# The gates' products of x made ahead of the recurrence and kept in DRAM

**Profile.** How to read it: one execution, slowest core, us unless ns; L and a number is a source line. 1 busy time by engine, 2 the same in 40 slices (tenths; PEclk the granted TensorE clock), 3 DMA queues, 4 the chain that set the end, 5 groups by cost and what they waited for, 6 DMA issues and landing times.

```text
span 442.2 us, 14647 instructions
## 1 busy us (share of the span) xinstructions
PE 366.5 (83%) x5523; PEld 321.8 (73%) x5523; DVE 321.5 (73%) x1283; ACT 216.3 (49%) x628; POOL 148.0 (33%) x238
## 2 busy tenths in 40 slices
PE   3766765777767798999998799999987998999991
PEld 2545554556655687999987689988976988999991
DVE  6588777897887488777689887688788644654483
ACT  2243435745766455666653456654645442444430
POOL 5010010012663002720573066274003736700561
PEclk9999999995955699999999999999999998999996
DMA  5572480091104012552443233334313525644221
GB/s 157 187 208 87 135 202 2 15 285 36 38 34 110 2 26 64 113 94 67 90 80 80 55 103 98 75 83 102 84 44 62 150 66 105 145 102 73 62 73 54
DMA packets 79901, 40.36 MB, mean 91 GB/s; under 512 B 36915, under 2 KB 76503, under 8 KB 79834
## 3 DMA queue, kind: packets, MB, share of 16 engines
q1 hardware_dynamic: 75706, 31.04, 29.5%
q0 software_dynamic: 3840, 7.87, 6.4%
q10 hardware_dynamic: 288, 0.52, 0.4%
HBM read 11.37 MB, written 19.66 MB: 70 GB/s over the span
## 4 chain that ended last, share of the span: by engine, by line
PE 47%; DVE 29%; ACT 9%; issue 8%; DMA 3%; POOL 3%; POOLq 0%; DVEq 0%; ACTq 0%
PE gate_ps L1001 7%; PE z_ps L1097 5%; PE z_ps L1100 5%; PE z_ps L1104 5%; PE z_ps L1101 5%; PE eo_ps L1135 5%; PE eo_ps L1131 4%; PE eo_ps L1132 4%; DVE h_lo L880 4%; ACT tanh_c L604 4%; DVE uv L919 4%; DVE gates L922 3%; PE gate_ps L961 3%; DVE h_a L927 3%; ACT gates L595 3%
## 5 line engine op out<-in xcount | busy, mean ns | idle before, releaser
L880 DVE SCALAR_TENSOR_TENSOR h_lo<-z_ps,h_hi 128x512 f16<-128x512 f32 x136 | 93.2, 686 | 37.1 <-ACT h_hi L583 36.1
L583 ACT ACTIVATE h_hi<-z_ps 128x512 f16<-128x512 f32 x136 | 80.4, 591 | 62.4 <-PE z_ps L1104 60.8
L1100 PE MATMUL z_ps<-x_parts,w 128*128 128x128 f16 x544 | 101.5, 223 | 0.0
L1104 PE MATMUL z_ps<-x_parts,w 128*128 128x128 f16 x544 | 101.1, 223 | 0.0
L1101 PE MATMUL z_ps<-x_parts,w 128*128 128x128 f16 x544 | 101.1, 223 | 0.0
L1131 PE MATMUL eo_ps<-w,h_hi 128*128 (+1 forms) x544 | 100.9, 222 | 0.0
L1135 PE MATMUL eo_ps<-w,h_lo 128*128 (+1 forms) x544 | 100.7, 222 | 0.2 <-issue 0.2
L1132 PE MATMUL eo_ps<-w,h_hi 128*128 (+1 forms) x544 | 100.6, 221 | 0.0
L1001 PEld LDWEIGHTS gate_ps<-h_a,wh_parts 128*128 128x128 f16 x1016 | 40.7, 100 | 61.7 <-DVE h_a L927 59.8
L1001 PE MATMUL gate_ps<-h_a,wh_parts 128*128 128x32 f16 x1016 | 47.4, 182 | 44.7 <-DVE h_a L927 44.4
L546 POOL DMA_INDIRECT x_sorted<-x_row,place x60 | 59.5, 991 | 56.1 <-DVE place L863 40.0
(11 more groups left out here) (185 smaller groups left out, 696.2 us busy)
## 6 DMA issues: line engine op xcount, KB each, us to landing
eo_sorted<-taken SPq DMA_DIRECT2D x19, 256.0 KB
x_sorted<-zeros SPq DMA_DIRECT2D x3, 1472.0 KB, 8.2
x_all<-in_x_dram SPq DMA_DIRECT2D x32, 64.0 KB
w_raw<-in_L_ffn_ew_dram SPq DMA_DIRECT2D x2, 1024.0 KB, 7.8
x_rows<-x_row SPq DMA_DIRECT2D x8, 256.0 KB, 2.7
out_dram<-x_all SPq DMA_DIRECT2D x32, 64.0 KB
x_sorted<-zeros SPq DMA_DIRECT2D x1, 1216.0 KB, 12.2
hs<-in_L_ffn_ew_dram SPq DMA_DIRECT2D x4, 256.0 KB, 4.1
```

What stands on the lines that cost most here:

```text
L583: nc.scalar.activation(h_hi[u % H_SLOTS][:, :], z_ps[u % Z_SLOTS][:, :], ACT.Relu).then_inc(s_relu, 1)
L880: nc.vector.scalar_tensor_tensor(h_lo[u % H_SLOTS][:, :], z_ps[u % Z_SLOTS][:, :], 0.0, h_hi[u % H_SLOTS][:, :], ALU.max, ALU.subtract).th ...
L1100: nc.tensor.matmul(out_k, w1[0][k][:, e, :], parts[:, 0, cols], start=False, stop=False, skip_group_check=True)
L1104: last = nc.tensor.matmul(out_k, w1[1][k][:, e, :], parts[:, 0, cols], start=False, stop=(k == KT - 1), skip_group_check=True)
```

**Old kernel.**

| | before |
|---|---|
| median of 3 runs | 443.63 us |
| profiled execution | 444.35 us (span 442.2 us) |
| TensorE busy | 366.5 us (83%) |
| VectorE busy | 321.5 us (73%) |
| ScalarE busy | 216.3 us (49%) |
| 256 matmul records of x's products (L961) | 68.5 us, 360 ns each |
| gate activations (L595), one a step, by stretch | 0 to 20 us: 4; 20 to 60: 20; 60 to 100: 16; 100 to 140: 14; 140 to 180: 15; 180 to 220: 18; 220 to 260: 14; 260 to 320: 26; 320 to 340: 6 |
| DMA moved | 40.36 MB |

**Reference program.**

```python
xW = jnp.einsum('ntd,dk->tnk', x, Wx) + b          # N=32, T=128, D=128, 4 gates
def step(carry, xw_t):
    prev_h, prev_c = carry
    a = xw_t + prev_h @ Wh
    ...
    next_c = f * prev_c + i * g
    next_h = o * jnp.tanh(next_c)
    return ((next_h, next_c), next_h)
_, hs = jax.lax.scan(step, (h0, c0), xW)
# normed = rms norm of hs; shared = relu(normed @ sw1 + sb1) @ sw2 + sb2
# routed = the two best of 8 experts of each token, weighted
x = x + shared + routed
```

**Patch.** Groups 0 and 1 get their products of x before and in step 0. For groups 2 to 25 TensorE turns x in step g, makes the bias and the four products in a row in step g + 1, in a bank of eo_ps, and ScalarE copies them to SBUF in step g + 2; groups 26 to 31 are done likewise from step 47 on. Groups 2 and 3 stay in SBUF; the other 28 are stored in DRAM (256 KB each, two stages) and loaded again (two buffers). In each fourth step ScalarE copies a group's products from SBUF into its gates' bank. The loads of w2, the biases and x's groups from 16 on are issued in steps 4 to 21. The cut diff:

```diff
-def turns_x(s):
-    g = s // GS + 2
-    return g if s % GS == 3 and g < G else None
-def primes(s):
+FIRST_EARLY, FIRST_PAUSE = 2, 26
+PAUSE = 47
+STAGES, RING = 2, 2
+def early_step(g):
+    return g if g < FIRST_PAUSE else PAUSE + g - FIRST_PAUSE
+def early_product(s):
+    return early_turn(s - 1)
+def early_take(s):
+    return early_turn(s - 2)
+def kept(g):
+    return g < FIRST_EARLY + RING
+def fills_bank(s):
     g = s // GS + 1
-    return (g, s % GS) if g < G else None
+    return g if s % GS == 2 and FIRST_EARLY <= g < G else None
+def fetch_step(g):
+    return max(GS * (g - 1 - RING) + 3, early_step(g) + 4)
...
+            def later_loads(s):
+                if 4 <= s < 8:
+                    if s == 4:
+                        load_w2(SHARED)
+                    load_w2(2 * (s - 4))
+                    load_w2(2 * (s - 4) + 1)
+                if 8 <= s < 12:
+                    load_group(16 + 2 * (s - 8), 5)
+                    load_group(17 + 2 * (s - 8), 5)
+                if 12 <= s < 18:
+                    (load_b2 if s % 2 else load_b1)((s - 12) // 2)
+                if 18 <= s < 22:
+                    load_group(24 + 2 * (s - 18), 6)
+                    load_group(25 + 2 * (s - 18), 6)
             for s in range(PLAN.end):
+                g = early_take(s)
+                if g is not None and not kept(g):
+                    sp.wait_ge(s_early_taken, g - FIRST_EARLY + 1)
+                    sp.dma_start(x_part[g], stage[g % STAGES][:, :]).then_inc(s_stage[g % STAGES], 16)
+                for g in range(FIRST_EARLY + RING, G):
+                    if fetch_step(g) == s:
...
+                        sp.wait_ge(s_bank, g - RING - FIRST_EARLY + 1)
+                        sp.dma_start(ring[g % RING][:, :], x_part[g]).then_inc(s_ring[g % RING], 16)
+                later_loads(s)
...
+                g = early_take(s)
+                if g is not None:
+                    act.wait_ge(s_early, g - FIRST_EARLY + 1)
+                    if kept(g):
+                        into = ring[g % RING]
+                    else:
+                        into = stage[g % STAGES]
...
+                        wait(act, s_stage[g % STAGES], 16 * staged_before(g % STAGES, g))
+                    nc.scalar.copy(into[:, :], eo_ps[g % 2][:, :]).then_inc(s_early_taken, 1)
+                g = early_turn(s)
+                if g is not None:
+                    act.wait_ge(s_early_turned, g - FIRST_EARLY + 1)
+                    wait(act, s_early, g - FIRST_EARLY - 1)
+                    nc.scalar.copy(x_t[g % 2][:, :], z_ps[0][:, 0:128]).then_inc(s_early_x, 1)
...
-                g = turns_x(s)
+                g = fills_bank(s)
                 if g is not None:
...
+                    act.wait_ge(s_gates_act, GS * (g - 1))
+                    nc.scalar.copy(gate_ps[g % 2][:, :], ring[g % RING][:, :]).then_inc(s_bank, 1)
...
+            def early(s):
...
+                g = early_turn(s)
+                if g is not None:
...
+                    nc.tensor.transpose(z_ps[0][:, 0:128], x_all[:, g, :], ident[:, :]).then_inc(s_early_turned, 1)
+                g = early_product(s)
+                if g is not None:
...
+                    wait(pe, s_early_taken, g - FIRST_EARLY - 1)
+                    start_bank(eo_ps[g % 2])
+                    pe.wait_ge(s_early_x, g - FIRST_EARLY + 1)
+                    add_x(eo_ps[g % 2], g).then_inc(s_early, 1)
...
-                if turns_x(s) is not None:
-                    turn_x(turns_x(s))
+                early(s)
...
-                if has_step(s) and primes(s) is not None:
...
-                    add_x(g, k)
```

More of the change, by code:

```diff
@@ L185, with units_before @@
 PLAN = Plan()
+def units_before(s):
+    return sum(at < s for at in PLAN.unit_at)
 def has_step(s):
@@ L194, in turns_rows, with early_turn @@
     return s // GS - 1 if s % GS == 0 and 0 < s <= T else None
-def turns_x(s):
-    g = s // GS + 2
-    return g if s % GS == 3 and g < G else None
-def primes(s):
+FIRST_EARLY, FIRST_PAUSE = 2, 26
[3 more added lines that the diff above has]
+    return g if g < FIRST_PAUSE else PAUSE + g - FIRST_PAUSE
+def early_turn(s):
+    found = [g for g in range(FIRST_EARLY, G) if early_step(g) == s]
+    return found[0] if found else None
+def early_product(s):
[5 more added lines that the diff above has]
+def fills_bank(s):
     g = s // GS + 1
-    return (g, s % GS) if g < G else None
+    return g if s % GS == 2 and FIRST_EARLY <= g < G else None
+def fetch_step(g):
+    return max(GS * (g - 1 - RING) + 3, early_step(g) + 4)
+assert not any(PAUSE - 1 <= s <= PAUSE + G - FIRST_PAUSE for s in PLAN.unit_at)
 class Uses:
@@ L218, in __init__ @@
                     self.order.append(("counts", c))
-            if turns_x(s) is not None:
-                self.order.append(("x", turns_x(s)))
     def of(self, name, i):
@@ L271, in adaln_ffn_kernel @@
         wx_raw, wh_raw = sb("wx_raw", [D, GATES * D]), sb("wh_raw", [D, GATES * D])
+        stage = [wx_raw, wh_raw]
+        ring = [sb(f"ring{i}", [D, GATES * D]) for i in range(RING)]
         wx, wh = sb("wx", [D, GATES * D]), sb("wh", [D, GATES * D])
@@ L370, in adaln_ffn_kernel @@
         x_rows = nc.dram_tensor("x_rows", (G * 128, 2 * D), F16, kind="Internal").ap()
+        x_part = [nc.dram_tensor(f"x_part{g}", (D, GATES * D), F32, kind="Internal").ap() for g in range(G)]
         eo_sorted = [nc.dram_tensor(f"eo_sorted{i}", (tiles(i) * 128, D), F32, kind="Internal").ap() for i in range(NC)]
@@ L382, in adaln_ffn_kernel @@
         s_gate_row, s_params, s_rw = sem("gate_bias_row"), sem("params_copied"), sem("rw_step")
+        s_early_turned, s_early_x, s_early, s_early_taken, s_bank = (sem(n) for n in (
+            "early_turned", "early_x_copied", "early_product", "early_taken", "bank_filled"))
+        s_stage = [sem(f"stage_dma{i}") for i in range(STAGES)]
+        s_ring = [sem(f"ring_dma{i}") for i in range(RING)]
         s_zero_c, s_xt01 = sem("cell_zeroed"), sem("first_x_copied")
@@ L407, in adaln_ffn_kernel, with staged_before, fetched_before @@
         ROUTE = 21
+        def staged_before(slot, g):
+            return sum(i % STAGES == slot and not kept(i) for i in range(FIRST_EARLY, g))
+        def fetched_before(slot, g):
+            return sum(i % RING == slot and not kept(i) for i in range(FIRST_EARLY, g))
         block = ctx.enter_context(nc.Block())
@@ L418, in _, with load_group @@
         def _(sp):
+            def load_group(g, i):
+                sp.dma_start(x_all[:, g, :], x[:, GS * g:GS * (g + 1), :].rearrange("n t d -> t n d")).then_inc(s_x[i], 16)
             def load_x(i):
                 for g in range(*X_BATCHES[i]):
-                    sp.dma_start(x_all[:, g, :], x[:, GS * g:GS * (g + 1), :].rearrange("n t d -> t n d")).then_inc(s_x[i], 16)
+                    load_group(g, i)
             sp.dma_start(given[0:N, :], cond).then_inc(s_given_in, 16)
@@ L436, in _, with load_w2, load_b1 @@
             load_x(3)
-            for p in range(3):
+            load_x(4)
+            sp.wait_ge(s_consts, 2)
+            def load_w2(e):
+                sp.dma_start(w2_raw(slice(e, e + 1))[:, 0, :, :],
+                             (sw2 if e == SHARED else ew2[e]).rearrange("(k p) o -> p k o", p=128)).then_inc(s_w2_in, 16)
+            def load_b1(p):
                 rows = slice(32 * p, 32 * p + KT)
@@ L440, in _, with load_b2 @@
                 sp.dma_start(b_raw[rows, SHARED, :], sb1.rearrange("(k m) -> k m", k=KT)).then_inc(s_rows_in, 16)
+            def load_b2(p):
                 row = slice(32 * p, 32 * p + 1)
@@ L443, in _ @@
                 sp.dma_start(b_raw[row, ROW_B2 + SHARED, :], sb2.rearrange("(a m) -> a m", a=1)).then_inc(s_rows_in, 16)
[L444 to L450, removed]
-            for s in range(PLAN.end):
+            def later_loads(s):
[12 more added lines that the diff above has]
+                    load_group(25 + 2 * (s - 18), 6)
+            for s in range(PLAN.end):
+                g = early_take(s)
[4 more added lines that the diff above has]
+                    if fetch_step(g) == s:
+                        sp.wait_ge(s_stage[g % STAGES], 16 * staged_before(g % STAGES, max(i + 1 for i in range(FIRST_EARLY, G) if early_step(i) + 2 <= s)))
+                        sp.wait_ge(s_bank, g - RING - FIRST_EARLY + 1)
+                        sp.dma_start(ring[g % RING][:, :], x_part[g]).then_inc(s_ring[g % RING], 16)
+                later_loads(s)
                 if s in ZERO_AT:
@@ L609, in _ @@
                     nc.scalar.mul(x_row[:, g, 0, :], misc_ps[:, 0:D], rms[:, g:g + 1]).then_inc(s_hi, 1)
+                g = early_take(s)
[5 more added lines that the diff above has]
+                        into = stage[g % STAGES]
+                        if g == FIRST_EARLY + RING:
+                            act.wait_ge(s_wx, 1)
+                            act.wait_ge(s_wh, 1)
```

(60 more changed lines are left out.)

**Outcome.** Run time went up by 2.5%.

The kernel became slower: 453.6 us (median of 4 runs, 452.07 to 454.41) against 442.12 us for the kernel before on the same chip, a ratio of 1.0249 (95% interval 1.0182 to 1.0316). The prediction had been 435 us, in a range of 425 to 445. The profiled execution took 454.41 us (span 452.3 us; before, 442.2 us).

A forecast was written before the change was run, and what follows sets the result against it. TensorE was taken to bound steps 54 to 127, with the recurrence's 2.06 us as a step's floor. Net: 443.6 - 10 - 3 + 3 + 2, about 435 us, range 425 to 445 us.

The forecast's parts named there:

- the price of the stores: Early steps: 22 stores of 256 KB must land within two steps or ScalarE waits, for perhaps 2 us.
- The strongest way to the other side: Early steps: late stores stall ScalarE 0.5 us in 24 steps, eight units lose 1 us each; 454 us (slower: chance 0.18).
- The gain in the unit steps: Steps 54 to 127, bounded by TensorE: 0.17 us a step comes back over about 60 steps, 10 us.
- The floor that the prediction set: Unit steps: a step can't fall much below an undisturbed step of the recurrence, gate to gate, 2.06 us.
- The gain around the half clock: Where the clock is 0.52: six groups' products leave the unit steps, TensorE is busier just before; some 3 us gained.
- The early engine work: Steps 2 to 27: ScalarE's two more copies a step fit, except in every fourth; 6 x 0.5 us, 3 us.

**Why the prediction was wrong.**

**The main cause.** The change lost its time in the first 29 steps, where the gates' products are stored to DRAM from two stage buffers: step 29 began 18.6 us later than before. ScalarE copies each group's products into a stage buffer, in order ahead of the next step's gates, and it can't copy before the buffer's last store has landed. With the stores, the fetches and the waits on them left out, and all of the added matmuls and copies kept, the kernel took 436.11 us and the early loss was 2.9 us. With all transfers in place, four stage buffers and fetches that wait for their own store alone (below, the mended kernel), it took 437.21 us, with an early loss of 1.7 us, and was faster than the kernel before (ratio 0.9874, 0.9819 to 0.993). So neither the engine work nor the bytes were the main cost, but the waits.

**Two waits that fed each other.** SyncE issues stores, fetches and late loads in one order. Ahead of a fetch it waited for all stores issued so far from the same stage buffer, also for the one it had issued a moment before: five such waits took 12.1 us of SyncE's time by 100 us. Behind them the next store went out late, at 37.97 us for one, landed at 42.52, and ScalarE, which wanted the buffer, stood 3.84 us; that step took 5.61 us instead of 2.06. The Trainium skill ("DMA: Bandwidth & Descriptors", in the part on the anatomy of one DMA) says that a wait on a semaphore is made on the issuing sequencer, ahead of dispatch, and not in the DMA engines; the trace agrees, as two loads and a store that were not concerned by the wait came out after it, from 36.79 to 37.97 us. With the narrow wait alone, each fetch waiting for the store of its own group, the kernel took 444.21 us and lost 9.0 us early; with four buffers alone 439.34 us, and 4.2 us early. Each edit thus takes away half of the early loss or more, and the two overlap: a late store costs only where the buffer is wanted again before it has landed.

**The step that failed: the price of the stores.** The prediction asked that a store land within two steps and put ScalarE's waits at perhaps 2 us. Measured are 12.2 us of such waits between 20 and 100 us, and 16.9 us between the early loss with two buffers and wide waits (18.6 us) and without any wait for a buffer (1.7 us). Two errors were in it. The budget isn't two steps: of the 4.1 us between two copies into one buffer the copy itself takes 0.6, which leaves 3.5 us, and with the narrow wait alone the stores on the path took 4.3 to 6.5 us although the median landing there was 3.0 and 3.1 us. By the Trainium skill's fit on the same page, which it gives for transfers that GpSimd issues (some 2.0 us fixed and the bytes at 436 GB/s), 256 KB would be 2.6 us, as an estimate; the stores here, issued by SyncE, took longer, also in the median. And the fetches' waits in SyncE's order weren't priced at all.

**The strongest way to the other side was half right.** It said that stores would queue behind the late loads and cost ScalarE 0.5 us in each of 24 steps, which with other terms gave 454 us; the measured 453.6 us came about otherwise, and that the two agree is luck. ScalarE's wait was not spread over the steps: up to step 29 single steps of 5.6, 4.8, 6.0 and 4.4 us made most of it, and ahead of the first three SyncE's wait for a fetch had held up the store. The second half, that a TensorE emptied in steps 26 to 33 would fall to the half clock and make the first eight units 1 us dearer each, cost nothing in the sum. The clock did fall: from 94 to 104 us it is 0.50, with TensorE busy 2.94 of 10 us. Step 34, the first with a unit, took 3.20 us at 0.50 instead of 2.68 us at 1.00. Yet the clock was back at 1.00 in step 37, and the kernel before was itself at 0.50 in steps 38 and 39. The four steps up to step 33 took 8.6 us, against 8.4 us before, and steps 34 to 46 took 39.6 us against 41.75.

**The gain in the unit steps was right in size.** Forecast were 10 us over some 60 steps; from step 62 to 126 the change gave 9.1 us, and 9.2 us with all waits mended. The floor that the prediction set, the recurrence's own 2.06 us, held: steps 66 to 84 took (221.88 - 179.76) / 18 = 2.34 us before and (237.38 - 200.19) / 18 = 2.07 us after. But TensorE doesn't bound all of these steps, as the prediction had it: from step 85 to 97, where VectorE does the routing and adds up the experts' results (busy 17.6 to 17.8 of 20 us before), nothing was gained (36.3 and 36.7 us). Nor are there 26 steps between 260 and 320 us, but 25, of 2.4 us and not 2.31: the counts by stretch in the table of the kernel before take an activation on a boundary twice.

**The gain around the half clock had the wrong sign.** Forecast were 3 us. The stretch from step 29 to 46 gave 1.9 us, but that from 46 to 62, where six groups' products were put into steps without units, lost 4.1 us: a net loss of 2.2 us. The pause without units alone, from step 46 to 54, lost 2.8 us, and 2.6 us without any store or fetch. Steps 48 and 49, 2.04 and 2.05 us before, took 2.84 and 2.73 us, as at the half clock (0.50 and 0.57) TensorE had no room for the products: in the mended kernel's timeline eight matmuls of one group take 1.91 us there, against 1.05 us at the full clock. Steps 46 and 50 lost 0.5 and 0.6 us in another way: there ScalarE's copy of a group's products into the gates' bank comes on top of its work on the weights and biases and stands ahead of the next gates, in step 50 at a clock of 1.00. Steps 51 to 53, with products too, but at the full clock and without that copy, took 2.03 to 2.17 us, against 2.05 before. After the pause step 54, the first with a routed unit, took 5.35 us instead of 4.10, and 3.51 us without stores and fetches: its chain runs through the loads of the first routed units, which SyncE issues behind a store and a fetch.

**The early engine work came out near its forecast by luck.** Forecast were 3 us, 0.5 us for ScalarE's copies in each fourth step, where it also scales rows; without any wait for a buffer the first 29 steps lost 1.7 us in all. But in the mended kernel the steps that scale rows hardly lost anything (steps 9, 13 and 17 took 2.10 us instead of 2.05 to 2.06), and those with the copy into a bank 0.1 us each (steps 6, 10, 14 and 18). Most of the 1.7 us lies in steps 0 and 3, 0.4 and 0.65 us longer, where TensorE makes a group's products; the eight matmuls of step 3 took 1.92 us although the clock is recorded as 1.00. Why is not shown.

In the sum, step 29 starts 18.6 us late, the stretches behind it change that by -1.9, +4.1, -9.1 and, from step 126 on, -1.5 us, and the span is 10.1 us longer. With the stores' waits at the forecast 2 us in place of 16.9, it would by this sum have been 4.8 us shorter.

**What to carry to other kernels.**

A buffer that goes out by DMA from an engine on the critical path needs as many slots as the landing time under load, not its median, divided by the time between two uses, and the engine's own write counts in it. Here that is (0.6 + 4.3 to 6.5) / 2.06, an estimate of 2.4 to 3.4 slots: with fetches that wait for their own store alone, two slots lost 9.0 us early and four 1.7 us, without a wait for a buffer (three were not run). Ahead of an issue in a shared queue wait only for what that transfer needs; every other transfer in the queue stands behind it. A change that moves work out of a full stretch should be judged stretch by stretch, by the start times of the steps: here a gain of 9 us was real and was hidden by a loss elsewhere. And a term that comes out near its forecast should still be looked for in the steps where it was put.

**What the runs showed of the hardware.**

- A store of 256 KB landed in 3.1 to 3.5 us in the median of the changed kernel and in 3.0 to 3.1 us in that of the kernel with the narrow wait, but those on the path of the latter took 4.3 to 5.0 us with loads and fetches around them, and 6.48 us behind a fill of 1,472 KB, of which SyncE's issuing took 3.47.
- The granted clock at half (0.50 from 94 to 104 us, TensorE busy 2.94 of 10 us) didn't lengthen steps that hold neither a unit nor a group's products: the shortest of them took 2.03 us, like the shortest steps at the full clock. It did lengthen those with a group's products, to 2.7 and 2.8 us at 0.57 and 0.50.
- Where ScalarE stalled, TensorE's clock fell too: in the stretch of the stalls, 40 to 60 us, it was 0.66 with TensorE busy 13.99 us, and 1.00 with 18.74 us in the same stretch of the kernel without stores and fetches.
